# Second expert layer of a four-layer graph and expert kernel: expert rows added to the output in memory by scatters with addition, in place of a store of all rows and a combining stage

## What was changed

In the routing stage the shares are computed earlier. The normalized rows and the two shares go to one array in memory of 258 numbers a row, and x itself is stored to the output array there. In the expert stage a slot's gather brings the shares with the rows, VectorE multiplies the slot's result by its share, and the scatter adds it to the output in memory. As a row's two choices may lie in any two slots, each scatter waits until the one before it has landed; the first also waits for x in the output. The combining stage is removed.

```diff
 # routing, SyncE
-                    move(sp, g.xn.rearrange("(t p) d -> p t d", p=P)[:, now, :], xn[:, now, :], xn_out)
+                    move(sp, by_tile(g.row_share)[:, now, 0:D], xn[:, now, :], xn_out)
+                for m in range(T // 5):
+                    now = slice(m * 5, (m + 1) * 5)
+                    move(sp, by_tile(g.out)[:, now, :], g.xr[:, now, :], g.base_out)
+                sp.wait_ge(shared, 1)
+                sp.dma_start(by_tile(g.row_share)[:, :, D:D + 2], g.shares[:]).then_inc(share_out, 16)
                 sp.wait_ge(xn_out, T // 5 * 32)
+                sp.wait_ge(share_out, 16)
...
 # experts, GpSimd
                     pool.indirect_dma_start(
-                        out=rows[:, i % ROWS, :], out_offset=None, in_=g.xn,
+                        out=rows[:, i % ROWS, :], out_offset=None, in_=g.row_share,
...
                 def scatter(i):
                     pool.wait_ge(y_ready, i + 1)
+                    if i >= 1:
+                        pool.wait_ge(y_out[(i - 1) % OUT], 16 * ((i - 1) // OUT + 1))
                     pool.indirect_dma_start(
-                        out=g.results2, out_offset=bass.IndirectOffsetOnAxis(ap=g.out_at[:, i:i + 1], axis=0),
-                        in_=y[:, i % OUT, :], in_offset=None, bounds_check=last_out,
-                        oob_is_err=False).then_inc(y_out[i % OUT], 16)
+                        out=g.out, out_offset=bass.IndirectOffsetOnAxis(ap=g.out_at[:, i:i + 1], axis=0),
+                        in_=y[:, i % OUT, :], in_offset=None, bounds_check=last_row,
+                        oob_is_err=False, compute_op=ALU.add).then_inc(y_out[i % OUT], 16)
...
                 for i in range(ROWS):
                     gather(i)
+                pool.wait_ge(g.base_out, T // 5 * 32)
...
 # experts, TensorE before it writes p_y again
-                        pe.wait_ge(y_ready, i - 1)
+                        pe.wait_ge(y_read, i - 1)
...
 # experts, VectorE
+                def first_share(i):
+                    dve.wait_ge(rows_in[i % ROWS], 16 * (i // ROWS + 1))
+                    V.tensor_tensor(share[:, i % 2, 0:1], rows[:, i % ROWS, D:D + 1], g.choice[:, i, 0:1],
+                                    ALU.mult).then_inc(half_shared, 1)
+
+                def second_share(i):
+                    dve.wait_ge(half_shared, i + 1)
+                    V.scalar_tensor_tensor(out=share[:, i % 2, 1:2], in0=rows[:, i % ROWS, D + 1:D + 2],
+                                           scalar=g.choice[:, i, 1:2], in1=share[:, i % 2, 0:1], op0=ALU.mult,
+                                           op1=ALU.add).then_inc(shared, 1)
...
-                    V.tensor_tensor(y[:, i % OUT, :], p_y[i % 2][0:P, 0:D],
-                                    g.b2_all[:, bass.ds(e, 1), :].rearrange("p a o -> p (a o)"), ALU.add).then_inc(y_ready, 1)
+                    V.tensor_tensor(biased[:, i % 2], p_y[i % 2][0:P, 0:D],
+                                    g.b2_all[:, bass.ds(e, 1), :].rearrange("p a o -> p (a o)"), ALU.add).then_inc(y_read, 1)
+                    dve.wait_ge(shared, i + 1)
+                    dve.wait_ge(y_read, i + 1)
+                    V.tensor_scalar(y[:, i % OUT, :], biased[:, i % 2], share[:, i % 2, 1:2], None, ALU.mult).then_inc(y_ready, 1)
...
 # after the expert stage
-        combine_second(nc, g)
```

More of the change, by code:

```diff
@@ L2335, in route_second @@
         xn_out, halfway = sem("xn_out_z"), sem("halfway")
+        shared, share_out = sem("shared_z"), sem("share_out_z")
         NQ = len(QUADS)
+        by_tile = lambda a: a.rearrange("(t p) d -> p t d", p=P)
         with nc.Block() as block:
@@ L2452, in _ @@
                 V.tensor_tensor(both[:], hot[:, 0], hot[:, 1], ALU.add).then_inc(picked, 1)
+                V.tensor_tensor(ratio[:], top[:, 1, :], top[:, 0, :], ALU.subtract).then_inc(asked, 1)
                 dve.wait_ge(counted, 2)
@@ L2461, in _ @@
                     now, hop = 1 - now, hop * 2
+                dve.wait_ge(answered, 1)
+                step(V.tensor_scalar_add(g.shares[:, :, 0], ratio[:], 1.0))
+                step(V.reciprocal(g.shares[:, :, 0], g.shares[:, :, 0]))
+                V.tensor_tensor(g.shares[:, :, 1], ratio[:], g.shares[:, :, 0], ALU.mult).then_inc(shared, 1)
                 step(V.tensor_scalar(tiles[:], totals[:, now, T - 1, :], 1.0 / P, (P // 2) / P, ALU.mult, ALU.add))
@@ L2500, in _ @@
                 step(V.tensor_copy(g.expert_of[:], owner[0:1, :]))
[L2502 to L2506, removed]
                 dve.wait_ge(listed, 1)
@@ L2512, in _ @@
                 step(V.tensor_scalar(free[:], token[:], 0.0, PAST + 1, ALU.is_equal, ALU.mult))
-                step(V.tensor_scalar(second[:], token[:], float(N), -float(N), ALU.is_gt, ALU.mult))
-                step(V.scalar_tensor_tensor(out=g.out_at[:], in0=token[:], scalar=-1.0, in1=free[:], op0=ALU.add,
+                step(V.tensor_scalar(g.choice[:, :, 1], token[:], float(N), None, ALU.is_gt))
+                step(V.tensor_scalar(g.choice[:, :, 0], g.choice[:, :, 1], -1.0, 1.0, ALU.mult, ALU.add))
+                step(V.scalar_tensor_tensor(out=second[:], in0=g.choice[:, :, 1], scalar=-float(N), in1=token[:], op0=ALU.mult,
                                             op1=ALU.add))
-                step(V.scalar_tensor_tensor(out=second[:], in0=token[:], scalar=-1.0, in1=second[:], op0=ALU.add,
+                step(V.scalar_tensor_tensor(out=g.out_at[:], in0=second[:], scalar=-1.0, in1=free[:], op0=ALU.add,
                                             op1=ALU.add))
-                step(V.tensor_scalar_max(g.row_at[:], second[:], 0.0))
+                step(V.tensor_scalar(g.row_at[:], second[:], -1.0, 0.0, ALU.add, ALU.max))
 def second_experts(nc, g):
@@ L2529, in second_experts @@
         ps = lambda n: [ctx.enter_context(nc.psum_tensor(unique(f"{n}{k}"), [128, 512], F32)) for k in range(2)]
-        rows, xT = sb("rows_v", [P, ROWS, D], F32), sb("xT_v", [128, 2, F, P], F32)
+        rows, xT = sb("rows_v", [P, ROWS, D + 2], F32), sb("xT_v", [128, 2, F, P], F32)
         hidden = sb("hidden_v", [P, 2, F2], F32)
         hidT, y = sb("hidT_v", [128, 2, M2, P], F32), sb("y_v", [P, OUT, D], F32)
+        share, biased = sb("share_v", [P, 2, 2], F32), sb("biased_v", [P, 2, D], F32)
         b1_rows, b1 = sb("b1_rows_v", [NE * M2, 128], F32), sb("b1_v", [128, NE, M2], F32)
@@ L2539, in second_experts @@
         down_done, y_ready = sem("down_done_v"), sem("y_ready_v")
+        y_read, half_shared, shared = sem("y_read_v"), sem("half_shared_v"), sem("shared_v")
         owner = lambda engine, i: engine.value_load(g.expert_of[0:1, i:i + 1], min_val=0, max_val=NE - 1)
@@ L2548, in _ @@
             def _(pool):
-                last_row, last_out = pool.to_reg(N - 1), pool.to_reg(2 * N - 1)
+                last_row = pool.to_reg(N - 1)
                 def gather(i):
@@ L2679, in _ @@
                     take_up(i)
+                    first_share(i - 1)
                     if i + 1 < NT:
                         take_x(i + 1)
+                    second_share(i - 1)
                     take_y(i - 1)
+                first_share(NT - 1)
+                second_share(NT - 1)
                 take_y(NT - 1)
[L2686 to L2719, removed]
 def second_ffn(nc, g):
@@ L2725, in second_ffn @@
         sb = lambda n, s, d: ctx.enter_context(nc.sbuf_tensor(unique(n), s, d))
-        g.shares = sb("shares", [P, 2, T], F32)
+        g.shares = sb("shares", [P, T, 2], F32)
         g.expert_of, g.b2_all = sb("expert_of", [1, NT], I32), sb("b2_all", [P, NE, D], F32)
+        g.choice = sb("choice", [P, NT, 2], F32)
         g.row_at, g.out_at = sb("row_at", [P, NT], U32), sb("out_at", [P, NT], U32)
         g.w1_all, g.w2_all = sb("w1_all", [128, NE, F, F2], F32), sb("w2_all", [128, NE, F2 // 128, D], F32)
+        g.base_out = nc.alloc_semaphore(name=unique("base_out"))
         w_all_in = nc.alloc_semaphore(name=unique("w_all_in"))
@@ L2736, in second_ffn @@
         second_experts(nc, g)
-        nc.clear_and_free_semaphores([w_all_in])
+        nc.clear_and_free_semaphores([w_all_in, g.base_out])
         nc.all_engine_barrier()
-        combine_second(nc, g)
 def prepare(nc, g):
@@ L2766, in program @@
     g.results = dram("results_dram", (N, D))
-    g.results2 = dram("results2_dram", (2 * N, D))
+    g.row_share = dram("row_share_dram", (N, D + 2))
     with ExitStack() as whole:
```

## The program it belongs to

```python
def _L1_ffn_ref(x, gamma, beta, Wr, br, W1, b1, W2, b2):   # E = 8 experts, K = 2, D = 256, H = 512
    xn = (x - mu) * rsqrt(var + EPS) * gamma + beta
    logits = xn @ Wr + br
    top_vals, top_idx = top_k(logits, 2)
    w = softmax(top_vals)                       # two shares for each row
    w_full = (w[..., None] * one_hot(top_idx, 8)).sum(-2)
    y = 0
    for e in range(8):
        h = gelu(xn @ W1[e] + b1[e])
        y = y + (h @ W2[e] + b2[e]) * w_full[..., e, None]
    return y
...
x = x + _L1_ffn_ref(layernorm(x), ...)          # the last layer; x is the output
```

## The kernel as it stood

| what | value |
|---|---|
| median of 3 runs | 2051.06 us |
| the profiled execution: its own time | 2045.7 us |
| the profiled execution: its span | 2044.0 us |
| routing stage, stretch 1652 to 1729 us | VectorE busy 55.5 us, TensorE 30.8 us |
| expert stage, stretch 1729 to 1997 us | TensorE busy 248.8 us of 268, VectorE 85.7, GpSimd 144.4, DMA share 0.20, granted clock 0.98 |
| combining stage, stretch 1997 to 2044 us | VectorE busy 22.5 us, TensorE 0, DMA share 0.79 |

### One profiled run, no edit

The page is one execution under the profiler, slowest core; times in us unless marked ns, Lnnn a source line. Parts: engine busy times, 40 slices in busy tenths (PEclk is TensorE's granted clock), DMA queues, the critical chain, the costliest instruction groups (busy, mean ns, idle before and its releaser), DMA issues. The chain is left out here.

```text
span 2044.0 us, 31143 instructions
## 1 busy us (share of the span) xinstructions
PE 1721.7 (84%) x10397; PEld 1192.1 (58%) x10397; DVE 950.8 (47%) x2156; ACT 514.5 (25%) x1213; POOL 347.2 (17%) x440
## 2 busy tenths in 40 slices
PE   3879999957898857999869999999999743999990
PEld 2669999957898624666624445555444322656660
DVE  8988999967674553445550001010100284333334
ACT  3437888861110021221120000000000020222220
POOL 0003333310000003332100000000000000455550
PEclk7999999988999777999979999999999866999995
DMA  4113444440005052334255533344655061122217
GB/s 82 38 57 117 140 141 139 138 128 2 33 33 130 1 166 67 111 117 126 69 154 156 146 108 110 108 113 133 183 143 155 20 202 61 48 57 59 58 47 188
DMA packets 118944, 208.84 MB, mean 102 GB/s; under 512 B 31799, under 2 KB 94924, under 8 KB 118453
## 3 DMA queue, kind: packets, MB, share of 16 engines
q1 hardware_dynamic: 90251, 178.46, 30.9%
q0 software_dynamic: 25056, 23.92, 4.3%
q10 hardware_dynamic: 3524, 5.00, 0.7%
HBM read 141.46 MB, written 68.19 MB: 103 GB/s over the span
## 5 line engine op out<-in xcount | busy, mean ns | idle before, releaser
L2157 PE MATMUL bank_w<-strips_w,room_w 125*128 125x500 f32 (+1 forms) x700 | 267.0, 543 | 29.2 <-DVE room_w L2204 27.2
L2157 PE MATMUL bank_w<-strips_w,later_w 125*128 125x500 f32 (+1 forms) x700 | 264.1, 538 | 3.2 <-DVE aggT_w L2211 1.6
L2157 PEld LDWEIGHTS bank_w<-strips_w,room_w 125*128 125x128 f32 x700 | 127.4, 192 | 171.1 <-issue 143.0
L2157 PEld LDWEIGHTS bank_w<-strips_w,later_w 125*128 125x128 f32 x700 | 126.0, 190 | 141.6 <-issue 139.7
L826 DVE TENSOR_TENSOR hot_b<-hot_b,marks 125x1512 bf16<-125x1512 bf16 (+1 forms) x175 | 150.9, 862 | 23.1 <-DVE hot_b L819 0.3
L920 PE MATMUL p_cw<-hot_b 125*125 125x252 bf16 x625 | 151.4, 278 | 5.7 <-ACT h L875 0.7
L855 POOL COPY degs_now<-marks 125x16 bf16 (+3 forms) x175 | 93.2, 533 | 337.9 <-PE p_cw L923 188.2
L923 PE MATMUL p_cw<-hot_b 125*125 125x126 bf16 x1250 | 150.3, 220 | 0.0
L923 PEld LDWEIGHTS p_cw<-hot_b 125*125 125x125 bf16 x1250 | 145.1, 138 | 0.0
L1907 PE MATMUL p_out_f<-w_first,hid_f 128*125 128x256 f32 x512 | 112.6, 381 | 0.8 <-ACT hid_f L1924 0.8
L2646 ACT ACTIVATE hidT_v<-p_h_v,b_v 128x125 f32<-128x125 f32 x232 | 65.5, 366 | 187.0 <-PE p_h_v L2605 186.9
(11 more groups left out here) (433 smaller groups left out, 2697.6 us busy)
## 6 DMA issues: line engine op xcount, KB each, us to landing
strips_w<-weights_dram SPq DMA_DIRECT2D x50, 875.0 KB
strips_w<-weights_dram SPq DMA_DIRECT2D x50, 492.2 KB
weights_dram<-h SPq DMA_DIRECT2D x100, 218.8 KB
w_first<-in_L_ffn_w_dram SPq DMA_DIRECT2D x16, 1024.0 KB
weights_dram<-h SPq DMA_DIRECT2D x75, 164.1 KB
w_all<-in_L_ffn_W_dram SPq DMA_DIRECT2D x16, 512.0 KB
y_u<-results_dram SPq DMA_DIRECT2D x10, 560.0 KB
strips_w<-weights_dram SPq DMA_DIRECT2D x50, 101.6 KB
```

The source lines that it names most:

```text
L2157: mm = nc.tensor.matmul(bank[2 * c + f][:, 0:k * P], rows[:, s, f * 128:(f + 1) * 128], strips[:, n % RING, lo:lo + k * P], start=(s == 0) ...
```

## Forecast, written ahead of the run

The prediction took a chain of additions through memory, 5.3 us a slot against TensorE's 4.41, to bound the expert stage. Its terms summed as 2051 - 42 + 51 + 4 = 2064 us; likeliest 2060 us, range 2018 to 2112.

## Timing with the edit

The edit cost 5.2% of the run time.

The changed kernel takes 2159.16 us (median of 4 runs, 2156.26 to 2163.94) against 2051.94 us for the kernel before in the same comparison: a ratio of 1.0525, 95% interval 1.0507 to 1.0543, so 107 us slower. The profiled execution has a span of 2158.4 us against 2044.0 us.

A forecast was written before the change was run, and what follows sets the result against it.

The forecast's parts named there:

- The combining stage is worth 42.4 us: End of the span: removing everything from the combining stage's first load on saves 42.4 us; last scatter, landing and barriers stay.
- A chain through memory: Expert stage: scatter to landing to next scatter, with a period above the 4.41 us that TensorE's slots take.
- A turn of that chain: Expert stage: wake-up 0.3, issue 1.2 and way 3.75 us make 5.3 us; 57 x 0.9 = 51 us more.
- the sum of 2064 us: Whole kernel: 2051 - 42 + 51 + 4 = 2064 us, before the likeliest time was put at 2060 us.
- The evidence for the way: Expert stage's end: last plain scatter landed, three barriers passed 4.6 us after issue; used in estimating an addition's way, 3.75 us.
- The routing stage costs 4 us: Routing stage: 10 more stores, 14.6 us of SyncE's queue, mostly fit; 4 us allowed for what sticks out and VectorE's steps.
- VectorE's work is hidden under the chain: Expert stage: VectorE's extra work is small and mostly hidden under the chain through memory.
- The other side: Expert stage: addition lands 2.9 us after issue like a gather, period 4.45 us under TensorE, 2015 us; chance of faster 0.40.

## Afterwards

### Why the prediction was wrong

The main cause, outright: each addition waits until the one before it has landed, and a turn of that chain takes 7.0 us, against 4.41 us a slot before. Over 57 turns the expert stage grew from 251.3 to 399.0 us, 148 us, and the removed combining stage gave 41.5 us back. With the wait alone taken away (each choice adding to rows of its own) the kernel took 2075.3 us in place of 2159.2, and the stretch from the first scatter to the last 300.0 us in place of 399.0; with that and two more buffers for gathered rows 2006.5 us, at 4.07 us a slot; with plain scatters in place of additions, wait kept, 2031.4 us. With the gathers taken out and additions and wait kept it stayed at 2151.4 us, in a single run, so the chain of additions sets the pace without them too. All of these leave something of the output out: the two with rows of their own lack the sum of the choices, the work of the combining stage that was worth 42 us, the one with plain scatters lacks x and the first of each row's two contributions, and the one without gathers works on wrong rows. So they show causes, and none is a faster kernel as it stands.

The steps of the prediction:

- *The combining stage is worth 42.4 us.* Right: from the last scatter to the end it is 6.7 us where it was 48.2, 41.5 us less.
- *A chain through memory (the issue of a scatter, its data's way to the landing, and the wake-up of the next issue) replaces TensorE as the pace.* Right in kind: GpSimd waited 171 us for additions to land, in 49 of 57 slots, and the chain that ended last runs through them.
- *A turn of that chain takes 0.3 us of wake-up, 1.2 us of issue and 3.75 us of way, 5.3 us, so the stage grows by 51 us.* This step failed: its terms were mis-sized, and the turn is 7.0 us and the growth 148 us. All three terms were too small. In the turn that starts at 1752.70 us, the issue took 2.03 us in place of 1.2: a scatter that adds takes GpSimd 2.00 us (median of 58), the same one without the addition 1.23 us. The wake-up, from the landing to the next issue, took 0.92 us in place of 0.3, which had been read from a wait for VectorE and not for a DMA. That this is the price of waiting for a DMA isn't shown: the changed kernel's first scatter, which no landing held, followed VectorE's rows by 0.97 us as well. The way took 4.13 us in place of 3.75, the upper half of the given range of 3.3 to 4.3. That makes 0.8 + 0.6 + 0.4 = 1.8 us in this turn; over all 57 it is 7.0 - 5.3 = 1.7 us a turn, 97 us, about the 95 us by which 2159 lies above the sum of 2064 us. The 5.3 us were close to a turn of plain scatters: in the run with these in place of the additions a turn took 4.7 to 5.2 us where the landing was the last to come.
- *The evidence for the way: the last plain scatter had landed, and three barriers had passed, 4.6 us after its issue.* It was weaker than it looked: the last five of the 58 slots of this input hold no rows. In the kernel before, the last scatter moved 128 packets and 0.00 MB between 1995.8 and 2000 us (the line below this list), so it bounded the landing of an empty scatter only. The last two empty additions of the changed kernel follow one another at 4.33 us; those with rows take 7.15 us on average, 2.8 us more for the rows. The trace shows these rows in packets of 1 KB where plain scatters move about 4 KB at a time.
- *The routing stage costs 4 us.* Nearly right: 2.4 us up to the first scatter.
- *VectorE's work is hidden under the chain.* Right in the changed kernel. With the chain gone it isn't: plain scatters without any wait still need 4.66 us a slot against 4.41 before. TensorE's weight loads waited 65 us for rows there, against 48 before. VectorE's added work may set the gathers back, or the gathers themselves may be slower, as they now carry the shares too and land 4.3 us after their issue in place of 4.1 (medians); no run took one of the two out alone.
- *The other side: an addition lands as fast as a gather and hides under TensorE at 4.45 us, 2015 us.* It didn't come about. Even plain scatters in the chain only came near it, with 4.77 us a slot and 2031.4 us.

The DMA of the kernel before, 1995.8 to 2000 us, with its last scatter:

```profile
DMA packets 128, 0.00 MB, mean 0 GB/s; under 512 B 128, under 2 KB 128, under 8 KB 128
```

The waiting can't simply be left out of the changed kernel, as its scatters add to rows that an earlier slot may also hold. The Trainium skill, "DMA: Bandwidth & Descriptors", section "Rules for kernel authors", says that an accumulating DMA reads its destination and writes it later, so that another's write that lands in between is lost, and tells to wait for the earlier one. No run here let two additions meet on a row; the unchained runs gave each choice rows of its own.

### What to carry to other kernels

A chain through memory has a price per link: issue, way and wake-up, here 2.0 + 4.1 + 0.9 us for an addition of 125 rows of 1 KB. Multiply it by the links and set it against the pace of the engine that it has to hide under before removing a stage of 42 us for it. Take each term from an operation of the same kind that carries data, and look at its packets: the last ones of a routed loop may be empty. If the writes can be given rows that never coincide, the chain goes, but the sum that the additions made comes back as work of its own. Then the next loop shows: here gathers that were issued behind scatters, which two more buffers freed. Whether two more buffers alone would speed up the kernel before, whose slots waited for rows too, no run here shows. And where a run adds work of its own, such as the early zeroing, compare the stretch that the question is about and not the whole time.

### What the runs showed of the hardware

- An indirect scatter with addition takes GpSimd 2.00 us to issue against 1.23 us without, for the same rows. An empty one takes 1.98 us as well, so it isn't the rows that make the issue long.
- Additions move row by row: 125 packets of 512 B to 2 KB for the 125 rows of a slot when no gather runs beside them, where gather and plain scatter move theirs in about 30 packets of 4 KB each.
- From an addition's landing to the next issue on GpSimd it took 0.9 us, against 0.32 us from the end of VectorE's rows to an issue in the kernel before. The first scatter of the changed kernel took 0.97 us behind VectorE's rows, and the one at 2142.96 us 0.31 us; what decides between the two is open.
- Unchained, additions overlap with gathers well: 4.07 us a slot in all, though in the chain one addition needs 6.2 us from the start of its issue to its landing.
